# Graph layers kernel: attended values of the random-feature attention kept in columns instead of turned to rows and back

## Chip, cores and metric

The kernel runs on one core of a Trainium2 chip, as one launch. The metric is the device time in microseconds (us), the median of the runs of one kernel. A core has five engines with their own queues: TensorE (PE, matmul; its weight loads are listed as PEld), VectorE (DVE), ScalarE (ACT), GpSimd (POOL) and SyncE (SP, DMA issue). They wait for each other on semaphores that the kernel places by hand.

## Reference, cut to what matters

625 nodes with 512 features pass through two "mixing" layers (L = 0, 1) with random-feature attention, one graph layer with edge softmax (L = 2), and a routed expert layer. All is float32. The change touches only the attention of the two mixing layers, 8 heads of 64:

```python
def softmax_kernel(data, proj, is_query, eps=0.0001):
    data_dash = jnp.einsum('bhnd,md->bhnm', data * normalizer, proj)      # 256 features
    ...
    return ratio * (jnp.exp(data_dash - diag - m) + eps)
# per layer and head, q' and k' being these features:
context = k'.T @ [v, 1]                 # 256 x 65: the last column sums the keys
o       = (q' @ context)[:, 0:64] / (q' @ context)[:, 64]
x       = x + concat(o) @ Wo + bo       # then layer norm and the MLP 512 -> 2048 -> 512
```

## Kernel before, in words

**Tiling.** The nodes are T = 5 tiles of P = 125. A matrix is held "in rows" (125 partitions, 5 tiles, 512) or "in columns" (128 partitions = features of a block k, KD = 4 blocks, 625 nodes). Products with weights split both operands into a high and a low part and take three matmuls for each block (`rows_product`, L480). That needs the columns form of the data with its high part (`YHIGH`, made by ACT) and low part (`YLOW`, made by DVE, L1539). Columns are cut for this in `columns(0)` = nodes 0 to 374 and `columns(1)` = 375 to 624.

**PSUM.** Eight banks are two rings of four: RA is emptied by ACT, RV by DVE. PE fills a bank when the job four places before it in that ring has been drained.

**One head** h of a mixing layer, on PE (queue order is the order of the code): `context(h)` (L567, five products of `V1` and the key features, DVE copies the result out, L1739); `context_turned(h)` (L574, two transposes; DVE copies them to `CTX`, L1743); `attend(h)` (L585, 65 output rows: 64 values and the denominator, in two column parts; ACT copies each to `OCOL`, L1303); `attended_turned` (L593, five transposes back to rows; DVE takes the reciprocal of 5 denominators per partition, L1717, and multiplies 320 values, L1718, into `O`). Between them stand the query features of the next pair of heads (`features("qd", ...)`, L559), their maximum on DVE (`q_max`, L1683; `q_bias`, L1689), their exponential on ACT (`q_exp`, L1283), and their transposes (`queries_turned`, L639, which DVE copies out with an added constant, L1724). Keys are exponentiated two heads at a time on ACT (`k_exp`, L1290) and finished on DVE (`key_features`, L1728). After heads 1, 3 and 5 DVE also makes the low part of a weight chunk (`low_part`, L1545). For h even PE runs context, attended_turned(h-1), context_turned, queries_turned(h+1), attend(h), features; for h odd it runs features, context_turned, attended_turned(h-1), attend(h), queries_turned(h+1).

**After head 7** comes `attended_turned(7)`, then `O` in rows is turned to columns (`transposes("oT", ...)`, L466, 20 transposes in three forms), copied out by ACT (L1211, L1213, L1218) and DVE (L1534), its low part made (L1539), and only then the output product `x1` runs (L480, 12 matmuls for each of 5 tiles). For each tile DVE adds it to the stream (L1861) and computes the layer norm (L1517, L1518, ACT square root L1194, L1522, L1523). In layer 0 DVE first makes four edge tables (L1851 to L1854), which stand in its queue ahead of L1861.

Of the kernel before, what the change touches and what calls it, by code (L numbers as in the profile page):

```python
# [106 lines left out]
def gps_layer(nc, A, out):  # L107
    ctx = ExitStack()
    with ctx:
# [42 lines left out]
        spare = sb("spare", [P, 1])  # L152
        CTX = sb("CTX", [128, 2, 2, DH + 1])
        ident = sb("ident", [128, 128])
# [19 lines left out]
        NQ = sb("NQ", [P, H, T])  # L174
        REC = sb("REC", [P, 2, T])
        EDGEN = placed("EDGEN", [128, 5 * EB])
# [24 lines left out]
        YTFREE = YT[:, :, :].rearrange("p k n -> p (k n)")  # L201
        OCOL = YTFREE[0:DH + 1, 0:2 * N].rearrange("p (s n) -> p s n", s=2)
        CTXT = YTFREE[0:DH + 1, 2 * N:2 * N + 2 * NF].rearrange("p (s n) -> p s n", s=2)
# [9 lines left out]
        QPT = [TRB[:, s * 1250:(s + 1) * 1250] for s in range(2)]  # L213
        O = Z

# [50 lines left out]


        w_high, w_low, col_high, col_low = sem("w_high"), sem("w_low"), sem("col_high"), sem("col_low")
        hid_high, hid_low, agg_high, agg_low = sem("hid_high"), sem("hid_low"), sem("agg_high"), sem("agg_low")
# [136 lines left out]
        def col_form(tag, L):  # L406

            return 3 * L + (("y1", "y2") if L == GNN else ("y1", "oT", "y2")).index(tag)

# [4 lines left out]
        def z_of(tag, L):  # L414
            return ZG if (tag, L) == ("y2", GNN) else Z

# [18 lines left out]
        def _(pe):  # L435
# [21 lines left out]
            def transposes(tag, L, src, c):  # L457

                t0, t1 = FORMS[c]
                if tag != "oT":  # L460
                    wait(z_ready, z_count(tag, L, t1))
# [11 lines left out]

            def rows_product(job, chunk, t, high=YHIGH, low=YLOW):

                b = bank_for(RV, job)
                w = chunk % WSLOTS
                for k in range(KD):
# [3 lines left out]
                ins.then_inc(RV.filled, 1)  # L482

# [36 lines left out]
            for L in range(LAYERS):  # L520
# [27 lines left out]
                if L != GNN:  # L548
# [29 lines left out]
                    def attend(h):  # L578
                        ready(RV, ("qt", L, h, 2))
                        ready(RV, ("ctx", L, h))  # L580
                        for c in range(2):
                            n0, n1 = columns(c)
                            b = bank_for(RA, ("ocol", L, h, c))
                            for mh in range(2):
                                ins = pe.matmul(b[0:DH + 1, 0:n1 - n0], CTX[:, h % 2, mh, :], QPT[h % 2][:, mh * N + n0:mh * N + n1],  # L585
                                                start=(mh == 0), stop=(mh == 1))
                            ins.then_inc(act_filled, 1)

                    def attended_turned(h):
                        ready(RA, ("ocol", L, h, 1))  # L590
                        b = bank_for(RV, ("o", L, h))
                        for t in range(T):
                            ins = pe.transpose(b[0:P, t * (DH + 1):(t + 1) * (DH + 1)], OCOL[:, h % 2, t * P:(t + 1) * P],  # L593
                                               ident[0:DH + 1, 0:DH + 1])
                        ins.then_inc(vec_filled, 1)

# [51 lines left out]
                    for h in range(H):  # L648

                        wait(kp_ready, H * L + h + 1)  # L650
                        context(h)
                        if h % 2 == 0:
                            if h:
                                attended_turned(h - 1)
                            context_turned(h)
                            for i in range(3):
                                queries_turned(h + 1, i)
                            attend(h)
                            if h + 2 < H:
                                features("qd", QT, h // 2 + 1, 0)  # L660
                                features("qd", QT, h // 2 + 1, 1)
                        else:
                            if h + 1 < H:
                                features("qd", QT, h // 2 + 1, 2)
                            context_turned(h)
                            attended_turned(h - 1)
# [4 lines left out]
                    attended_turned(H - 1)  # L671
                    ready(RV, ("o", L, H - 1))
                else:
# [56 lines left out]
                if L != GNN:  # L730
                    transposes("oT", L, O, 0)
                    transposes("oT", L, O, 1)
                    transposes("oT", L, O, 2)
                for t in range(T):
                    if t >= T - 2:
                        transposes("y2", L, z_of("y2", L), t - (T - 2))
                    if L != GNN:
                        column_form_ready("oT", L, 0 if t < CHUNKS[0][1] else 1)
                        rows_product(("x1", L, t), c0 + 3, t)
                    else:  # L740
# [410 lines left out]
        def _(act):  # L1151
# [83 lines left out]
            for L in range(LAYERS):  # L1235
# [23 lines left out]
                if L != GNN:  # L1259
# [27 lines left out]
                    def k_exp(h):  # L1287
# [3 lines left out]
                        ins.then_inc(kexp_done, 1)  # L1291

                    q_exp(0, 0)
                    q_exp(0, 1)
# [4 lines left out]
                    for h in range(H):  # L1299
                        for c in range(2):  # L1300
                            n0, n1 = columns(c)
                            b = fill_of(("ocol", L, h, c))
                            nc.scalar.copy(OCOL[:, h % 2, n0:n1], b[0:DH + 1, 0:n1 - n0]).then_inc(act_drained, 1)  # L1303
                        if h % 2 == 0 and h + 2 < H:
                            for g in range(3):
                                q_exp(h // 2 + 1, g)
                        if h % 2 and h + 3 < H:
                            k_exp(h + 3)
                            k_exp(h + 4)
# [41 lines left out]
                if L != GNN:  # L1351
                    for c in range(3):
                        from_column_form("oT", L, c)
                begin_form("y2", L)
# [137 lines left out]
        def _(dve):  # L1492
# [115 lines left out]
            for L in range(LAYERS):  # L1608
# [55 lines left out]
                if L != GNN:  # L1664
# [48 lines left out]

                    def take_o(h):
                        b = fill_of(("o", L, h))
                        o = b[0:P, 0:T * (DH + 1)].rearrange("p (t e) -> p t e", t=T)
                        then(V.reciprocal(REC[:, h % 2, :], o[:, :, DH]))  # L1717
                        V.tensor_tensor(O[:, :, h * DH:(h + 1) * DH], o[:, :, 0:DH],  # L1718
                                        REC[:, h % 2, :].unsqueeze(2).to_broadcast([P, T, DH]), ALU.mult).then_inc(vec_drained, 1)

# [16 lines left out]
                    for h in range(H):  # L1737
# [3 lines left out]
                        def take_context():  # L1741
                            b = fill_of(("ctx", L, h))
                            V.tensor_copy(CTX[:, h % 2, :, :], b[:, 0:2 * (DH + 1)].rearrange("p (m e) -> p m e", m=2)).then_inc(vec_drained, 1)  # L1743

                        if h % 2 == 0:
                            if h:
# [22 lines left out]
                        if h in (1, 3, 5):  # L1769
                            low_part(WPER * L + {1: 3, 3: 4, 5: 5}[h])  # L1770
                    take_o(H - 1)
                else:
# [66 lines left out]
                    for j, t0, t1 in ((0, 0, T - 1), (1, T - 1, T)):  # L1839
                        wait(agg_high, j + 1)  # L1840
                        V.tensor_tensor(AGGLOW[:, :, t0 * P:t1 * P], AGG[:, :, t0 * P:t1 * P], AGGHIGH[:, :, t0 * P:t1 * P].bitcast(F32),
                                        ALU.subtract).then_inc(agg_low, 1)
                if L != GNN:
                    for c in range(3):
                        from_column_form("oT", L, c)
                        low_columns("oT", L, c)
                dve.wait_ge(vec_step, resid_step)
# [312 lines left out]
```

## Time and profile before

| | us |
|---|---|
| median of 3 runs (1120.95 to 1121.82) | 1121.58 |
| the profiled execution | 1122.31 |
| its span, first to last instruction | 1120.3 |
| PE busy | 1006.6 (90%) |
| DVE busy | 683.2 (61%) |
| ACT busy | 542.0 (48%) |
| mean granted TensorE clock | 0.977 |

Busy shares are means over all stages; the mixing layers' attention with the output product behind it lies at about 93 to 183 us (L = 0) and 395 to 484 us (L = 1). A row of the timeline gives start, duration, engine, line, operation, output and inputs, how many instructions the row holds, and in square brackets how long the engine stood idle before it and what it waited for. Durations of one instruction include its latency, so instructions that follow each other closely overlap.

### The profile page before, as it was taken

The page shows a single profiled execution, that of the slowest core. Times are in us where ns is not written, and L with a number is a line of the kernel's source. Part 1 is how long each engine was busy: PE and PEld are TensorE (multiplying, and loading weights), DVE is VectorE, ACT ScalarE, POOL GpSimd, SP SyncE. Part 2 cuts the span into 40 slices and gives each one's busy share as a digit, 9 for nine tenths or more (in the row PEclk, how much of TensorE's full clock was granted, in tenths as well). Part 3 has the DMA queues.
Part 4 walks back from the last instruction along what each step waited for, and adds up shares of the span by engine and source line. Part 5 has one row for each costly group of instructions (what it writes and reads, how often), then busy time and mean ns, then how long its engine had stood idle before and what let it go on. Part 6 is the DMA issues. An engine that isn't in the chain of part 4 may idle for free.

```text
span 1120.3 us, 15881 instructions
## 1 busy us (share of the span) xinstructions
PE 1006.6 (90%) x5995; PEld 751.4 (67%) x5995; DVE 683.2 (61%) x1282; ACT 542.0 (48%) x917; POOL 279.3 (25%) x237
## 2 busy tenths in 40 slices
PE   2889879799999999899999988989999898999893
PEld 2866557788878665588889866768888643444341
DVE  7766767767774678573445489958444772444344
ACT  2466534433425664263333479846332223666561
POOL 6102100044433445544441134310000050000004
PEclk9999999899999999999999999989999999999897
DMA  8995401132233121123336546122420786679925
GB/s 248 240 242 185 162 1 38 38 78 49 69 86 96 2 39 3 2 61 81 77 79 154 149 127 160 41 67 76 147 75 1 287 285 200 213 241 371 334 90 166
DMA packets 97627, 141.69 MB, mean 126 GB/s; under 512 B 47524, under 2 KB 47646, under 8 KB 96928
## 3 DMA queue, kind: packets, MB, share of 16 engines
q1 hardware_dynamic: 38942, 84.03, 22.0%
q0 software_dynamic: 49568, 40.52, 16.6%
q10 hardware_dynamic: 9042, 16.13, 4.6%
q8 instruction: 49, 0.80, 0.3%
q14 instruction: 26, 0.21, 0.1%
HBM read 111.58 MB, written 28.88 MB: 125 GB/s over the span
## 4 chain that ended last, share of the span: by engine, by line
PE 67%; DVE 15%; ACT 7%; issue 6%; DMA 2%; POOL 2%; ACTq 1%; SPq 1%; POOLq 0%; DVEq 0%
PE bank L491 20%; PE bank L780 14%; PE bank L480 6%; PE bank L893 5%; PE bank L559 2%; PE bank L907 2%; PE bank L684 2%; PE bank L585 2%; PE bank L696 2%; PE bank L708 2%; PE bank L818 2%; DMA EWS<-in_L_ffn_expert_w_dram 2%; DVE WLOW L1545 1%; PE bank L639 1%; ACT EXPB L1283 1%
## 5 line engine op out<-in xcount | busy, mean ns | idle before, releaser
L1074 POOL DMA_INDIRECT pair_table<-ATTRS,idx x80 | 168.0, 2100 | 303.1 <-DMA pair_table<-ATTRS,idx 201.9
L491 PE MATMUL bank<-YHIGH,WHIGH 128*128 128x314 f32 (+1 forms) x576 | 181.2, 315 | 12.3 <-DVE YLOW L1539 5.3
L491 PE MATMUL bank<-YHIGH,WLOW 128*128 128x314 f32 (+1 forms) x576 | 178.0, 309 | 0.0
L491 PE MATMUL bank<-YLOW,WHIGH 128*128 128x314 f32 (+1 forms) x576 | 178.0, 309 | 0.0
L491 PEld LDWEIGHTS bank<-YHIGH,WHIGH 128*128 128x128 f32 x576 | 110.6, 192 | 16.4 <-issue 11.4
L491 PEld LDWEIGHTS bank<-YLOW,WHIGH 128*128 128x128 f32 x576 | 110.3, 191 | 0.2
L491 PEld LDWEIGHTS bank<-YHIGH,WLOW 128*128 128x128 f32 x576 | 110.2, 191 | 0.0
L1359 ACT ACTIVATE ARENA<-bank,COLS 128x314 f32<-128x314 f32 (+1 forms) x96 | 49.6, 522 | 119.4 <-PE bank L491 119.3
L893 PE MATMUL bank<-EWS,ZB 128*64 x288 | 100.1, 490 | 3.1 <-issue 1.8
L780 PE MATMUL bank<-WHIGH,HTHIGH 128*125 128x512 f32 x240 | 96.2, 401 | 0.0
L780 PE MATMUL bank<-WHIGH,HTLOW 128*125 128x512 f32 x240 | 95.2, 397 | 0.0
L780 PE MATMUL bank<-WLOW,HTHIGH 128*125 128x512 f32 x240 | 95.2, 397 | 0.0
L1545 DVE TENSOR_TENSOR WLOW<-W,WHIGH 128x2048 fp32r<-128x2048 f32 x35 | 81.2, 2321 | 6.0 <-ACT WHIGH L1199 6.0
L1199 ACT CAST WHIGH<-W 128x2048 fp32r<-128x2048 f32 x36 | 68.2, 1909 | 32.3 <-DMA W<-in_L_mix_W_dram 14.8
L893 PEld LDWEIGHTS bank<-EWS,ZB 128*64 128x64 f32 x288 | 38.0, 137 | 56.2 <-issue 56.2
L895 PE MATMUL bank<-EW1B,ZB 128*64 128x384 f32 x216 | 73.0, 488 | 0.0
L1947 DVE TENSOR_TENSOR HTLOW<-ARENA,HTHIGH 128x625 fp32r<-128x625 f32 x48 | 38.3, 806 | 44.0 <-ACT HTHIGH L1383 44.0
L1922 DVE TENSOR_TENSOR MX<-bank,MX 125x512 f32<-125x512 f32 x40 | 27.4, 689 | 51.1 <-PE bank L780 51.1
L907 PE MATMUL bank<-EWS,PROJ 128*64 x108 | 52.0, 619 | 4.2 <-ACT PROJ L1474 4.2
L780 PEld LDWEIGHTS bank<-WHIGH,HTLOW 128*125 128x125 f32 x240 | 44.8, 187 | 11.6
L780 PEld LDWEIGHTS bank<-WHIGH,HTHIGH 128*125 128x125 f32 x240 | 44.9, 187 | 10.8
L780 PEld LDWEIGHTS bank<-WLOW,HTHIGH 128*125 128x125 f32 x240 | 44.9, 187 | 10.7
(345 smaller groups left out, 2136.8 us busy)
## 6 DMA issues: line engine op xcount, KB each, us to landing
EWS<-in_L_ffn_expert_w_dram SPq DMA_DIRECT2D x16, 1536.0 KB, 12.5
W<-in_L_mix_W_dram SPq DMA_DIRECT2D x16, 1024.0 KB, 5.4
EWS<-in_L_ffn_expert_w_dram SPq DMA_DIRECT2D x16, 768.0 KB, 14.7
pair_table<-zero POOLq DMA_DIRECT2D x5, 2441.4 KB, 45.0
ARENA<-pair_table POOLq DMA_DIRECT2D x5, 2187.5 KB, 11.4
W<-in_L_gnn_W_dram SPq DMA_DIRECT2D x8, 1024.0 KB, 5.3
YT<-turn_rows ACTq DMA_DIRECT2D x34, 194.0 KB, 5.4
slot_in<-zero POOLq DMA_DIRECT2D x18, 256.0 KB, 3.8
```

The costliest lines, as they stand in the source:

```text
L480: ins = pe.matmul(b[0:P, :], X[:, k, t * P:(t + 1) * P], Wp[:, w, k, :], start=(k == 0 and i == 0), stop=(k == KD - 1 and i == 2))
L491: ins = pe.matmul(b[:, 0:n], Wp[:, w, k, m * 128:(m + 1) * 128], X[:, k, n0:n0 + n], start=(k == 0 and i == 0), stop=(k == KD - 1 and i == 2))
L780: ins = pe.matmul(b[0:P, :], X[:, f % 8, t * P:(t + 1) * P], Wp[:, ch % WSLOTS, f % 4, :], start=(f % 4 == 0 and i == 0), stop=(f % 4 == 3 ...
L893: pe.matmul(H_BANK[s][half][0:BLOCK, 0:NI], x_a, EW1[:, bass.ds(slot, 1), k, half * NI:(half + 1) * NI], start=(k == 0), stop=(k == KD - 1))
L895: ins = pe.matmul(H_BANK[s][half][BLOCK:ROWS_TURN, 0:NI], x_b, EW1B[k][:, half * NI:(half + 1) * NI], start=(k == 0), stop=(k == KD - 1))
L907: pe.matmul(O_BANK[0:BLOCK, :], t_a, EW2[:, bass.ds(slot, 1), k, :], start=(k == 0), stop=(k == KI - 1))
L1074: pool.indirect_dma_start(out=pair_table[:, :], out_offset=bass.IndirectOffsetOnAxis(ap=idx[:, j:j + 1], axis=0), in_=VC[:, j, :], in_offs ...
L1199: nc.scalar.copy(WHIGH[:, c % WSLOTS, :, :], weight(c)).then_inc(w_high, 1)
L1359: nc.scalar.activation(HT[:, f % 8, n0 + skip:n0 + n], b[:, skip:n], ACT.Gelu, bias=col("b1", L, f))\
L1545: V.tensor_tensor(WLOW[:, c % WSLOTS, :, :], weight(c), WHIGH[:, c % WSLOTS, :, :].bitcast(F32), ALU.subtract)\
L1922: V.tensor_tensor(dst[:, t, :], b[0:P, :], dst[:, t, :], ALU.add).then_inc(vec_drained, 1)
L1947: V.tensor_tensor(HTLOW[:, f % 8, :], HT[:, f % 8, :], HTHIGH[:, f % 8, :].bitcast(F32), ALU.subtract).then_inc(hid_low, 1)
```

## The change

The product of `attend` now has 128 output rows. `CTX` is widened: for an even head its first 64 columns are the values and the other 64 all repeat the denominator column; for an odd head the halves are swapped. So 64 PSUM rows hold the attended values and 64 rows hold the same denominators, once for each feature. ACT copies the values to `OT` (columns form) and the denominators to `DENP`. DVE takes, for each pair of heads, the reciprocal of all of `DENP` (128 partitions x 625) and multiplies `OT` by it; ACT makes the high part (`OHIGH`), DVE the low part (`OLOW`). The turns to rows and back to columns are gone. The last pair is divided in two column parts. The output product begins with blocks 0 to 2 of its first two tiles and takes block 3 when that is ready. Z of the second layer norm moves to another buffer.

```diff
-        OCOL = YTFREE[0:DH + 1, 0:2 * N].rearrange("p (s n) -> p s n", s=2)
+        DENP = YTFREE[:, 0:2 * N].rearrange("p (s n) -> p s n", s=2)
+        CTX = YTFREE[:, 2 * N + 2 * NF:2 * N + 4 * NF].rearrange("p (s m e) -> p s m e", s=2, m=2)
-        O = Z
+        OT, OLOW, OHIGH = ZB[:, 0:KD * N].rearrange("p (k n) -> p k n", k=KD), AGGLOW, HTLOW[:, 0:KD, :]
+        ZA = ARENA[0:P, 7680:10240].rearrange("p (t d) -> p t d", t=T)
+        OT_PARTS = [(k, 0, N) for k in range(KD - 1)] + [(KD - 1, *columns(c)) for c in range(2)]
...
 PE, attend
-                                ins = pe.matmul(b[0:DH + 1, 0:n1 - n0], CTX[:, h % 2, mh, :], ...
+                                ins = pe.matmul(b[:, 0:n1 - n0], CTX[:, h % 2, mh, :], ...
-                    def attended_turned(h): ...          (and its calls)
 PE, output product
-                    transposes("oT", L, O, 0)
-                    transposes("oT", L, O, 1)
-                    transposes("oT", L, O, 2)
+                    begun = [bank_for(RV, ("x1", L, t)) for t in range(2)]
+                    wait(ot_low, ot_count(L, KD - 1))
+                    for t in range(2):
+                        rows_part(begun[t], c0 + 3, t, range(KD - 1), OHIGH, OLOW)
...
+                        wait(ot_low, ot_count(L, KD if t < CHUNKS[0][1] else KD + 1))
 ACT
+                    def ot_high_part(i):
+                        k, n0, n1 = OT_PARTS[i]
+                        wait(ot_ready, ot_count(L, i + 1))
+                        nc.scalar.copy(OHIGH[:, k, n0:n1], OT[:, k, n0:n1]).then_inc(ot_high, 1)
...
-                            nc.scalar.copy(OCOL[:, h % 2, n0:n1], b[0:DH + 1, 0:n1 - n0]).then_inc(act_drained, 1)
+                            nc.scalar.copy(DENP[at:at + DH, h // 2 % 2, n0:n1], b[den_at:den_at + DH, 0:n1 - n0])
+                            nc.scalar.copy(OT[at:at + DH, h // 2, n0:n1], b[at:at + DH, 0:n1 - n0]).then_inc(act_drained, 1)
                         (after q_exp:)
+                        if h % 2 == 0 and h:
+                            ot_high_part(h // 2 - 1)
 DVE
-                    def take_o(h): ...                   (and its calls)
+                    def ot_part(i):
+                        k, n0, n1 = OT_PARTS[i]
+                        wait(act_drained, RA.count(("ocol", L, 2 * k + 1, 0 if n1 < N else 1)))
+                        then(V.reciprocal(DENP[:, k % 2, n0:n1], DENP[:, k % 2, n0:n1]))
+                        V.tensor_tensor(OT[:, k, n0:n1], OT[:, k, n0:n1], DENP[:, k % 2, n0:n1], ALU.mult).then_inc(ot_ready, 1)
+                    def ot_low_part(i):
+                        k, n0, n1 = OT_PARTS[i]
+                        wait(ot_high, ot_count(L, i + 1))
+                        V.tensor_tensor(OLOW[:, k, n0:n1], OT[:, k, n0:n1], OHIGH[:, k, n0:n1].bitcast(F32), ALU.subtract).then_inc(ot_low, 1)
...
+                            V.tensor_copy(CTX[:, h % 2, :, at:at + DH], turned[:, :, 0:DH])
+                            V.tensor_copy(CTX[:, h % 2, :, den_at:den_at + DH], turned[:, :, DH:DH + 1].to_broadcast([128, 2, DH])).then_inc(vec_drained, 1)
                         if h % 2 == 0:
-                            if h:
-                                take_o(h - 1)
                             take_context()
                             for i in range(3):
                                 take_queries(h + 1, i)
+                            if h:
+                                ot_part(h // 2 - 1)
+                            if h + 2 == H:
+                                ot_low_part(0)
+                                ot_low_part(1)
                             if h + 2 < H:
                                 for g in range(2):
                                     q_max(h // 2 + 1, g)
                         else:
                             take_context()
-                            take_o(h - 1)
...
-                    take_o(H - 1)
+                    ot_low_part(2)
+                    ot_part(3)
+                    ot_part(4)
+                    ot_low_part(3)
+                    ot_low_part(4)
...
-                if L != GNN:
-                    for c in range(3):
-                        from_column_form("oT", L, c)
-                        low_columns("oT", L, c)
```

## Rows read from the trace of the kernel before

**Rows 1.** The page: busy us, share of the span, instructions.
```profile
PE 1006.6 (90%) x5995; PEld 751.4 (67%) x5995; DVE 683.2 (61%) x1282; ACT 542.0 (48%) x917; POOL 279.3 (25%) x237
```

**Rows 2.** Stretches: us, busy by engine, granted clock; heads 2 to 3 of layer 0.
```profile
110.30:127.20 16.90, 15.36 (x92) 10.08 (x91) 13.01 (x27) 11.09 (x26) 4.68 (x9) 1.00 0.78 308
```

**Rows 3.** Timeline of heads 2 and 3, layer 0.
```profile
114.14 0.34 PE L574 MATMUL bank<-ident,YT 65*128 65x65 f32 x2 [0.92 <-DVE YT L1739]
...
118.75 1.29 DVE L1683 TENSOR_REDUCE QM<-bank 125x2 f32<-125x512 f32 x2 [2.21 <-PE bank L559]
...
122.04 0.33 PEld L559 LDWEIGHTS bank<-PROJ,QK 64*125 64x125 f32 x4 [0.60 <-ACT EXPB L1283]
...
122.70 0.34 PE L574 MATMUL bank<-ident,YT 65*128 65x65 f32 x2
...
123.08 0.29 DVE L1743 COPY CTX<-bank 128x130 f32<-128x130 f32 x1 [0.73 <-PE bank L574]
123.42 0.19 PEld L585 LDWEIGHTS bank<-TRB,CTX 128*65 128x65 f32 x2
...
123.85 0.49 DVE L1718 TENSOR_TENSOR ZB<-bank,REC 125x320 f32<-125x320 f32 x1
...
124.26 0.75 DVE L1683 TENSOR_REDUCE QM<-bank 125x1 f32<-125x256 f32 x2
...
126.19 1.29 PE L639 MATMUL bank<-ident,EXPB 125*128 125x125 f32 x10 [0.45 <-ACT EXPB L1283]
```

**Rows 4.** Reciprocals and like-sized operations by line: ns least/median/most, starts, shape.
```profile
L1522 DVE RECIPROCAL rstd<-sd x25: 162/163/166, 172.2 to 876.8; 125x1 f32<-125x1 f32 x25
...
L1812 DVE RECIPROCAL rden<-rden x20: 165/165/166, 640.1 to 731.4; 125x2 f32<-125x2 f32 x20
...
L1571 DVE TENSOR_TENSOR rstd_z<-mv,rstd x1: 166/166/166, 10.4 to 10.4; 125x5 f32<-125x5 f32 x1
...
L2016 DVE RECIPROCAL TRB<-TRB x1: 189/189/189, 887.3 to 887.3; 125x5 f32<-125x5 f32 x1
```

**Rows 5.** Operations of the new sizes, by line.
```profile
L1947 DVE TENSOR_TENSOR HTLOW<-ARENA,HTHIGH x48: 795/806/815, 201.4 to 846.7; 128x625 fp32r<-128x625 f32 x48
...
L1383 ACT CAST HTHIGH<-ARENA x48: 712/715/718, 200.7 to 846.0; 128x625 fp32r<-128x625 f32 x48
...
L1303 ACT COPY YT<-bank x32: 363/419/467, 100.0 to 458.7; 65x375 f32<-65x375 f32 x16, 65x250 f32<-65x250 f32 x16
```

**Rows 6.** Timeline from head 7 of layer 0 to the first residual add.
```profile
154.41 0.42 DVE L1739 COPY YT<-bank 65x256 f32<-65x256 f32 x1 [3.32 <-PE bank L567]
...
155.61 2.32 PE L585 MATMUL bank<-TRB,CTX 128*65 128x375 f32 x8
...
157.12 0.47 ACT L1303 COPY YT<-bank 65x375 f32<-65x375 f32 x1 [4.51 <-PE bank L585]
...
165.15 0.79 PE L480 MATMUL bank<-WHIGH,YHIGH 128*125 128x512 f32 x1 [2.83 <-DVE YLOW L1539]
...
167.54 0.49 DVE L1851 CAST EXPB<-ATTRS 125x640 bf16<-125x640 f32 x1
...
170.19 0.68 DVE L1861 TENSOR_TENSOR MX<-bank,MX 125x512 f32<-125x512 f32 x1
```

**Rows 7.** The same in layer 1.
```profile
456.30 2.32 PE L585 MATMUL bank<-TRB,CTX 128*65 128x375 f32 x8
...
470.38 0.69 DVE L1861 TENSOR_TENSOR MX<-bank,MX 125x512 f32<-125x512 f32 x1 [2.06 <-PE bank L480]
```

**Rows 8.** Stretches: us, busy by engine and instructions, granted clock, DMA.
```profile
33.40:34.50 1.10, 1.10 (x8) 1.10 (x9) 1.10 (x3) 0.00 (x0) 0.15 (x1) 1.00 1.06 319
...
740.10:741.50 1.40, 1.40 (x4) 1.10 (x5) 0.39 (x1) 0.00 (x0) 0.00 (x0) 0.50 0.90 112
165.20:168.40 3.20, 3.20 (x8) 2.51 (x9) 2.49 (x5) 2.15 (x3) 0.00 (x0) 0.50 0.00 0
169.00:175.00 6.00, 6.00 (x28) 4.70 (x26) 5.06 (x11) 0.59 (x2) 0.00 (x0) 1.00 0.00 0
```

More of the change, by code:

```diff
@@ L152, in gps_layer @@
         spare = sb("spare", [P, 1])
-        CTX = sb("CTX", [128, 2, 2, DH + 1])
         ident = sb("ident", [128, 128])
@@ L174, in gps_layer @@
         NQ = sb("NQ", [P, H, T])
-        REC = sb("REC", [P, 2, T])
         EDGEN = placed("EDGEN", [128, 5 * EB])
@@ L265, in gps_layer @@
         smax_ready, sexp_done, p_ready = sem("smax_ready"), sem("sexp_done"), sem("p_ready")
+        ot_ready, ot_high, ot_low = sem("ot_ready"), sem("ot_high"), sem("ot_low")
         w_high, w_low, col_high, col_low = sem("w_high"), sem("w_low"), sem("col_high"), sem("col_low")
@@ L406, in col_form, with ot_count @@
         def col_form(tag, L):
-            return 3 * L + (("y1", "y2") if L == GNN else ("y1", "oT", "y2")).index(tag)
+            return 2 * L + ("y1", "y2").index(tag)
+        OT_PARTS = [(k, 0, N) for k in range(KD - 1)] + [(KD - 1, *columns(c)) for c in range(2)]
+        def ot_count(L, parts):
+            return len(OT_PARTS) * L + parts
         Z_ORDER = [("y1", 0), ("y2", 0), ("y1", 1), ("y2", 1), ("y1", 2), ("y2", 2), ("yf", 0)]
@@ L414, in z_of @@
         def z_of(tag, L):
-            return ZG if (tag, L) == ("y2", GNN) else Z
+            return Z if tag != "y2" else ZG if L == GNN else ZA
         def z_count(tag, L, tiles):
@@ L459, in transposes @@
                 t0, t1 = FORMS[c]
-                if tag != "oT":
-                    wait(z_ready, z_count(tag, L, t1))
+                wait(z_ready, z_count(tag, L, t1))
                 for k in range(KD):
@@ L472, in column_form_ready, with rows_part @@
                 wait(col_low, 3 * col_form(tag, L) + 2 + c)
-            def rows_product(job, chunk, t, high=YHIGH, low=YLOW):
-                b = bank_for(RV, job)
+            def rows_part(b, chunk, t, ks, high, low):
                 w = chunk % WSLOTS
-                for k in range(KD):
+                for k in ks:
                     for i, (X, Wp) in enumerate(high_low(high, low, WHIGH, WLOW)):
@@ L481, in rows_product @@
                                         start=(k == 0 and i == 0), stop=(k == KD - 1 and i == 2))
-                ins.then_inc(RV.filled, 1)
+                return ins
+            def rows_product(job, chunk, t, high=YHIGH, low=YLOW):
+                rows_part(bank_for(RV, job), chunk, t, range(KD), high, low).then_inc(RV.filled, 1)
             def columns_product(ring, job, chunk, m, c):
@@ L584, in attend @@
                             for mh in range(2):
-                                ins = pe.matmul(b[0:DH + 1, 0:n1 - n0], CTX[:, h % 2, mh, :], QPT[h % 2][:, mh * N + n0:mh * N + n1],
+                                ins = pe.matmul(b[:, 0:n1 - n0], CTX[:, h % 2, mh, :], QPT[h % 2][:, mh * N + n0:mh * N + n1],
                                                 start=(mh == 0), stop=(mh == 1))
                             ins.then_inc(act_filled, 1)
[L589 to L595, printed above, removed]
                     ready(RV, ("proj",))
@@ L652, in _ @@
                         if h % 2 == 0:
-                            if h:
-                                attended_turned(h - 1)
                             context_turned(h)
@@ L665, in _ @@
                             context_turned(h)
-                            attended_turned(h - 1)
                             attend(h)
@@ L670, in _ @@
                                     queries_turned(h + 1, i)
-                    attended_turned(H - 1)
-                    ready(RV, ("o", L, H - 1))
                 else:
@@ L737, in _ @@
                     if L != GNN:
-                        column_form_ready("oT", L, 0 if t < CHUNKS[0][1] else 1)
-                        rows_product(("x1", L, t), c0 + 3, t)
+                        wait(ot_low, ot_count(L, KD if t < CHUNKS[0][1] else KD + 1))
+                        if t < 2:
+                            rows_part(begun[t], c0 + 3, t, range(KD - 1, KD), OHIGH, OLOW).then_inc(RV.filled, 1)
+                        else:
+                            rows_product(("x1", L, t), c0 + 3, t, OHIGH, OLOW)
                     else:
@@ L1302, in _ @@
                             b = fill_of(("ocol", L, h, c))
-                            nc.scalar.copy(OCOL[:, h % 2, n0:n1], b[0:DH + 1, 0:n1 - n0]).then_inc(act_drained, 1)
+                            at, den_at = DH * (h % 2), DH * (1 - h % 2)
+                            nc.scalar.copy(DENP[at:at + DH, h // 2 % 2, n0:n1], b[den_at:den_at + DH, 0:n1 - n0])
+                            nc.scalar.copy(OT[at:at + DH, h // 2, n0:n1], b[at:at + DH, 0:n1 - n0]).then_inc(act_drained, 1)
                         if h % 2 == 0 and h + 2 < H:
@@ L1351, in _ @@
                 if L != GNN:
-                    for c in range(3):
-                        from_column_form("oT", L, c)
+                    for c in range(2):
+                        ot_high_part(KD - 1 + c)
                 begin_form("y2", L)
@@ L1712, in _ @@
                     q_bias(0, 4, T, 1)
[L1714 to L1719, printed above, removed]
+                    def ot_part(i):
[7 more added lines that the diff above has]
+                        V.tensor_tensor(OLOW[:, k, n0:n1], OT[:, k, n0:n1], OHIGH[:, k, n0:n1].bitcast(F32), ALU.subtract).then_inc(ot_low, 1)
                     def take_queries(h, i):
@@ L1742, in take_context @@
                             b = fill_of(("ctx", L, h))
-                            V.tensor_copy(CTX[:, h % 2, :, :], b[:, 0:2 * (DH + 1)].rearrange("p (m e) -> p m e", m=2)).then_inc(vec_drained, 1)
+                            turned = b[:, 0:2 * (DH + 1)].rearrange("p (m e) -> p m e", m=2)
+                            at, den_at = DH * (h % 2), DH * (1 - h % 2)
+                            V.tensor_copy(CTX[:, h % 2, :, at:at + DH], turned[:, :, 0:DH])
+                            V.tensor_copy(CTX[:, h % 2, :, den_at:den_at + DH], turned[:, :, DH:DH + 1].to_broadcast([128, 2, DH])).then_inc(vec_drained, 1)
                         if h % 2 == 0:
-                            if h:
-                                take_o(h - 1)
                             take_context()
@@ L1842, in _ @@
                                         ALU.subtract).then_inc(agg_low, 1)
-                if L != GNN:
-                    for c in range(3):
-                        from_column_form("oT", L, c)
-                        low_columns("oT", L, c)
                 dve.wait_ge(vec_step, resid_step)
```

## Prediction

> **What bounds the kernel now.** I read the page first. PE is busy for 90% of the span and DVE for 61% [rows 1], which says that PE's work counts on average, not who ends a wait in this stage. So I cut out one pair of heads: 16.90 us, in which PE is busy 15.36 and DVE 13.01 [rows 2]. Both have little left. Then I read the timeline of that pair for its waits. PE waits 0.92 us for DVE's copy of the context, because DVE is still at a weight chunk's low part; DVE then has one real hole, 2.21 us, before it can take the maxima of the next query features; in the odd head PE waits 0.45 us for the exponentials, which waited for DVE's maxima, which stood behind the division of the head before [rows 3]. The loop is a ring through all three engines, and DVE is in most of its links. Last I read the tail: from the last attend (155.61) to the output product (165.15) PE does transposes and waits, 2.83 us at the end, and the first residual add comes at 170.19, 14.58 us after that attend; in layer 1 it is 470.38 - 456.30 = 14.08 [rows 6, 7].
>
> **The change, part by part, for one layer.**
>
> *The turns that go, inside the loop.* In even heads the five transposes back lay within PE's wait for DVE (the 0.92 us remain after them): nothing is gained. In odd heads attend started at 123.42, right after them. The copy of CTX, which it needs too, started at 123.08 and took 0.29 [rows 3]. It is now two copies of 128 elements; the second adds some 0.20 us, so attend starts 0.2 later, not earlier. What is gained is the division's place on DVE: the maxima that started at 124.26 start at about 123.57, so the exponentials end 0.69 earlier. PE then is the later one: it waited 0.45 us and now comes 0.2 later, so each pair gains 0.25 us.
>
> *Attend itself.* The moving columns stay the same, so only the weight load grows from 65 to 128 columns. The load of 0.19 us for two is short beside the matmuls [rows 3, 6]; I take 0 and at most 0.05 us per head.
>
> *ACT.* Each ocol copy (0.42 us) becomes two, and three 0.72 us high parts join [rows 5]. In the even heads ACT waits for DVE's bias anyway; in the odd heads they delay only key exponentials that are needed a pair later. I take 0, with up to 1 us per layer at the other end.
>
> *The reciprocal, which decides.* Before, one instruction took 5 denominators per partition; now it takes 625. The trace has no wide reciprocal. It has three narrow ones: 1 element 163 ns, 2 elements 165, 5 elements 189, while a product of 5 elements takes 166 [rows 4]. From 2 to 5 elements that is 24 ns for 3 elements, 8 ns each; a multiply of 625 takes 806 ns, some 1 ns per element [rows 5]. Taken on, 625 elements cost 0.165 + 623 x 0.008 = 5.2 us (5.3 with rounding up to 8.3). Bounds: from below 0.81 us, if it runs like the multiply and the 24 ns are a fixed cost; a middle reading gives the 23 ns above the product of 5 as an extra of 4.6 ns per element, with its own 1 ns 5.6, so 3.7 us. I take 5.3, since the slope between two medians that vary by 1 ns is the nearest row.
>
> The Trainium skill speaks for both ends in one page. VectorE: DVE Perf Modes, section "Walkthrough: the 8-slice pipeline in each mode", says that the 1x mode is the fallback for everything and gives a result per cycle, by which a reciprocal of 625 would cost about what the multiply does; the same section says that Reciprocal is an iterative divide with a repeat count of 8, by which an estimate is 625 x 8 / 0.96 GHz = 5.2 us. The slope of the trace agrees with the second.
>
> *Heads 2 to 5.* A division is 5.3 + 0.8 + 0.05 for the wait between = 6.15 us on DVE, put ahead of the maxima. The hole there is 2.21 us, so the maxima, the exponentials behind them, the third part of the query features, the context copy (queued behind the maxima) and attend come 3.95 us later. Less 0.25: +3.7 us per pair, twice: +7.4. Pair 0/1 has no division: -0.25.
>
> *Heads 6 and 7.* After the queries DVE was idle for 3.32 us [rows 6]. Now it does a division and two low parts (2 x 0.8): 7.75 us. Head 7's context copy is 4.45 late, attend another 0.2: +4.65.
>
> *The tail.* Call the start of the last attend S. ACT's copy of the first part starts at S + 1.5 [rows 6]; with two copies it is done at S + 2.35. Then DVE: 375 elements: reciprocal 3.25, multiply 0.55; 250 elements: 2.2 and 0.42; two waits 0.1: S + 8.85. Low parts 0.55 and 0.42: S + 9.8. PE meanwhile does 18 matmuls of the begun tiles at 0.23 us until S + 6.5 and waits for the low part of block 3 to S + 9.4. In layer 0 the four edge tables (170.19 - 167.54 = 2.65 us) stand in DVE's queue before the add, so the add is at S + 12.45, against 14.58 before: -2.1. In layer 1 the add is set by PE's last three matmuls at about S + 10.6, against 14.08: -3.5. Everything behind the add is a chain through DVE of the same length as before. If the half clock after the wait returns, it is no worse than before.
>
> *The clock.* At 165.15 PE came out of 2.83 us idle and the granted clock was 0.50 (1.2 GHz) for over 3 us: 8 matmuls in 3.20 us where later 28 ran in 6.00; at 740 it was 0.50 too, at 33.4, after a like wait, 1.00 [rows 8]. In the changed kernel PE stands idle about 4.1 us in heads 3 and 5 and 5 us in head 7, each longer than any of these. I take the fall: about 1.0 us more on features and attend per pair, 1.3 on the last attend: +3.3 per layer. The other end is 0.
>
> *Sum.* Layer 0: -0.25 + 7.4 + 4.65 - 2.1 = +9.7; layer 1: +8.3; clock 2 x 3.3 = 6.6. Together +24.6 us. The profiled execution took 1122.3 (span 1120.3), so 1146.9; the median of the runs is 0.7 lower, so 1146.
>
> **The rivals.**
>
> *A, my forecast: wide reciprocals cost about 8 ns per element and the clock falls.* 1146. Chance 0.58. Its own range is 1138 to 1153.
>
> *B, the same, but the clock holds or the price is lower.* Without the fall 1140. At 5.6 ns per element a division is 1.6 us shorter; it counts three times and once more in the tail, so 4 x 1.6 = 6.4 per layer, 12.8 both: 1133, or 1127 if the clock holds too. Chance 0.26.
>
> *C, the other side: the wide reciprocal runs like the multiply.* Then a division is 1.65 us and fits in the 2.21 us hole; in head 6 1.65 + 1.6 fits in 3.32. Each pair gains 0.25 (three of them), the last attend loses 0.2. In the tail DVE is done at S + 5.3; layer 0 adds at S + 7.95 (-6.6), layer 1 at S + 7.5, when PE has finished the first tile (-6.6). Per layer -7.15, together -14.3: 1107. For it speaks that one-element and two-element reciprocals cost no more than other small operations [rows 4]; against it the step at five. Chance 0.13. The 1x rule of the Trainium skill (VectorE: DVE Perf Modes, the section named above) is this rival's.
>
> *D, no change.* A layer's loss without the clock is four times the price r of a wide reciprocal less a constant: from the sum, 4r - 11.5 in layer 0 and 4r - 12.9 in layer 1. It is zero at r = 3.05 us, 4.6 ns per element. No row lies there. Chance 0.03.
>
> **How the numbers follow.** About 0.2% of the time (2.2 us) is what can be told from no change here. Slower is A and B, 0.84; same D, 0.03; faster C, 0.13. The forecast is A's. The range must leave out no more than 0.2: it leaves out C and D (0.16) and the cheapest corner of B, and reaches from 1130 to 1154 (A with 1 us more of ACT per layer and two further waits of a few us).
>
> **What would show it.** In the profile of the changed kernel: reciprocals of 128x625 with a mean of 5.2 to 5.4 us (3.3 and 2.2 for the last two), 30 us of DVE a layer where there was almost none; no idle DVE before the maxima in heads 2 and 4, PE idle some 4 us before L559's third part and 5 before head 7's turn; a granted clock of 0.5 behind these; the first residual add 12.5 and about 10.6 us after the last attend. I am wrong if the reciprocal of 625 takes under 3 us (then C), if the clock stays at 1.00 (then 1140), or if the two copies per ocol part hold back PSUM banks in the even heads.

## The result: 1.4% slower, and the profile after

| | before | changed |
|---|---|---|
| median of 4 runs, us | 1121.7 (1120.95 to 1123.3) | 1137.75 (1135.87 to 1138.1) |
| ratio to before, 95% interval | | 1.0138 (1.012 to 1.0155) |
| span of the profiled execution | 1120.3 | 1135.8 |
| DVE busy / PE busy | 683.2 / 1006.6 | 710.8 / 1002.2 |
| mean granted TensorE clock | 0.977 | 0.970 |

The forecast was 1146 in 1130 to 1154: the direction is right and the range holds the time; the size is 8 us too high, and the time lies just below the likeliest case's own 1138 to 1153.

PE lost 120 matmul instructions and 4.4 us of work, DVE gained 27.6 us. The page (busy us, share, instructions), as in [rows 1]:

```profile
PE 1002.2 (88%) x5875; PEld 749.4 (66%) x5875; DVE 710.8 (63%) x1278; ACT 553.6 (49%) x929; POOL 280.5 (25%) x237
```

The new operations by line (ns least/median/most, starts, shapes):

```profile
L1727 DVE RECIPROCAL YT<-YT x10: 1710/4052/4056, 117.4 to 482.9; 128x625 f32<-128x625 f32 x6, 128x375 f32<-128x375 f32 x2, 128x250 f32<-128x250 f32 x2
L1728 DVE TENSOR_TENSOR ZB<-ZB,YT x10: 419/810/812, 121.5 to 484.7; 128x625 f32<-128x625 f32 x6, 128x375 f32<-128x375 f32 x2, 128x250 f32<-128x250 f32 x2
L1297 ACT CAST HTLOW<-ZB x10: 400/712/716, 129.0 to 485.1; 128x625 fp32r<-128x625 f32 x6, 128x375 fp32r<-128x375 f32 x2, 128x250 fp32r<-128x250 f32 x2
```

A reciprocal of 625 takes 4.05 us, five times the product behind it. The timeline of heads 2 and 3 in layer 0, which answers to [rows 3]:

```profile
115.07 0.34 PE L583 MATMUL bank<-ident,YT 65*128 65x65 f32 x2 [1.41 <-DVE YT L1753]
...
117.39 4.05 DVE L1727 RECIPROCAL YT<-YT 128x625 f32<-128x625 f32 x1
...
121.48 0.81 DVE L1728 TENSOR_TENSOR ZB<-ZB,YT 128x625 f32<-128x625 f32 x1
122.20 1.28 DVE L1693 TENSOR_REDUCE QM<-bank 125x2 f32<-125x512 f32 x2
...
125.51 0.87 PE L568 MATMUL bank<-PROJ,QK 64*125 64x256 f32 x4 [2.44 <-ACT EXPB L1284]
126.31 0.48 PE L583 MATMUL bank<-ident,YT 65*128 65x65 f32 x2
126.83 0.29 DVE L1759 COPY YT<-bank 128x128 f32<-128x128 f32 x1 [1.42 <-PE bank L583]
127.04 0.28 DVE L1760 COPY YT<-bank 128x128 f32<-128x128 f32 x1
127.24 0.74 DVE L1693 TENSOR_REDUCE QM<-bank 125x1 f32<-125x256 f32 x2
127.37 4.53 PE L594 MATMUL bank<-TRB,YT 128*128 128x375 f32 x8 [0.58 <-DVE YT L1760]
...
131.70 1.75 PE L640 MATMUL bank<-ident,EXPB 125*128 125x125 f32 x10
```

The maxima at 122.20 have no hole in front of them any more: it was 2.21 us, and the division takes 4.8. What follows is the second loss. The attend of head 3 takes 4.53 us, where it took 2.3, and the granted clock is at its half level (0.50, 1.2 GHz) while it runs (stretch, busy by engine, then granted clock; the last row is head 7):

```profile
120.00:123.00 3.00, 3.00 (x18) 1.66 (x14) 2.96 (x4) 0.00 (x0) 0.00 (x0) 1.00 0.00 0
125.50:128.70 3.20, 2.61 (x8) 1.43 (x9) 1.83 (x6) 1.75 (x6) 0.00 (x0) 0.56 0.00 0
129.00:132.00 3.00, 3.00 (x8) 2.00 (x8) 0.65 (x1) 1.70 (x5) 0.00 (x0) 0.50 0.03 5
...
167.40:170.70 3.30, 2.70 (x6) 1.65 (x7) 1.21 (x3) 0.00 (x0) 0.00 (x0) 0.50 0.02 5
```

The tail of layer 0, as [rows 6], and two rows of layer 1, as [rows 7]:

```profile
165.51 1.52 DVE L1733 TENSOR_TENSOR AGGLOW<-ZB,HTLOW 128x625 fp32r<-128x625 f32 x2
...
167.41 0.48 PE L583 MATMUL bank<-ident,YT 65*128 65x65 f32 x2 [3.36 <-DVE YT L1753]
...
168.48 4.53 PE L594 MATMUL bank<-TRB,YT 128*128 128x375 f32 x8 [0.58 <-DVE YT L1760]
171.38 0.46 ACT L1310 COPY YT<-bank 64x375 f32<-64x375 f32 x1 [5.04 <-PE bank L594]
...
172.36 2.50 DVE L1727 RECIPROCAL YT<-YT 128x375 f32<-128x375 f32 x1 [3.21 <-ACT ZB L1311]
...
178.04 0.50 PE L485 MATMUL bank<-WHIGH,HTLOW 128*125 128x512 f32 x1 [0.42 <-DVE AGGLOW L1733]
...
180.98 0.68 DVE L1880 TENSOR_TENSOR MX<-bank,MX 125x512 f32<-125x512 f32 x1
...
476.04 4.53 PE L594 MATMUL bank<-TRB,YT 128*128 128x375 f32 x8 [0.58 <-DVE YT L1760]
...
486.66 0.69 DVE L1880 TENSOR_TENSOR MX<-bank,MX 125x512 f32<-125x512 f32 x1 [0.69 <-PE bank L485]
```

Where the 16 us come from, by the starts of the attends, of the first residual add and of the MLP's first matmul:

| stretch, us | L = 0 before | after | L = 1 before | after |
|---|---|---|---|---|
| attend 0 to attend 2 | 16.90 | 16.50 | 16.97 | 16.57 |
| attend 2 to attend 4 | 17.64 | 22.61 | 16.90 | 20.38 |
| attend 4 to attend 6 | 16.91 | 20.69 | 16.91 | 20.44 |
| attend 6 to attend 7 | 5.67 | 8.86 | 5.67 | 8.86 |
| attend 7 to first add | 14.58 | 12.50 | 14.08 | 10.62 |
| first add to MLP | 13.42 | 13.97 | 13.70 | 13.56 |
| difference | | +10.0 | | +6.2 |

The rows from attend 0 to the first add are what the change touches. Together they are 142.2 us before and 158.0 after, +15.8.

### The profile page after: what moved, and what is told of

The parts are those of the page before. It is cut to its first block, busy times and chain, and to the rows that moved or that the text cites. A ratio compares the mean times of both kernels' runs of the same rounds, so it can differ in the third digit from the quotient of the medians.

```text
span 1135.8 us, 15639 instructions
## 1 busy us (share of the span) xinstructions
PE 1002.2 (88%) x5875; PEld 749.4 (66%) x5875; DVE 710.8 (63%) x1278; ACT 553.6 (49%) x929; POOL 280.5 (25%) x237
## 4 chain that ended last, share of the span: by engine, by line
PE 61%; DVE 19%; ACT 6%; issue 6%; DMA 4%; POOL 2%; SPq 1%; ACTq 1%; POOLq 0%; DVEq 0%
PE bank L500 18%; PE bank L781 14%; PE bank L894 5%; PE bank L485 4%; DVE YT L1727 3%; PE bank L594 3%; PE bank L908 2%; PE bank L568 2%; PE bank L680 2%; DVE WLOW L1555 2%; PE bank L692 2%; DVE TRB L1738 2%; PE bank L819 2%; DMA W<-in_L_gnn_Wo_dram 2%; PE bank L704 1%
## 5 line engine op out<-in xcount | busy, mean ns | idle before, releaser
L568 PE MATMUL bank<-PROJ,QK 64*125 64x256 f32 x320 | 44.8, 399 | 16.1 <-ACT EXPB L1284 9.8
L594 PE MATMUL bank<-TRB,YT 128*128 128x375 f32 (+1 forms) x128 | 48.2, 531 | 4.7 <-DVE YT L1760 4.7
## 6 DMA issues: line engine op xcount, KB each, us to landing
EWS<-in_L_ffn_expert_w_dram SPq DMA_DIRECT2D x16, 1536.0 KB, 13.4
EWS<-in_L_ffn_expert_w_dram SPq DMA_DIRECT2D x16, 768.0 KB, 14.6
```

Of the source, the lines that this page charges most:

```text
L568: ins = pe.matmul(two[e][0:P, m0:m0 + NF], x[r0:r0 + DH, hp, t * P:(t + 1) * P], PROJ[r0:r0 + DH, L % 2, e, :], start=True, stop=True)
L594: ins = pe.matmul(b[:, 0:n1 - n0], CTX[:, h % 2, mh, :], QPT[h % 2][:, mh * N + n0:mh * N + n1], start=(mh == 0), stop=(mh == 1))
```

## Experiments

The runs after the first pair were on three other chips, where the kernel before varied more (1118.97 to 1126.71 in 17 runs, 1122.07 to 1127.05 in 7, 1116.69 to 1128.77 in 23). So ratios are given, each to the kernel before on the same chip, and beside them the start of the router's first MAX8, which comes before the experts: 887.8 before and 903.8 after. The start of the router is one profiled execution's and also holds what varied ahead of the attention: attend 0 of layer 0 began at 98.49 before and between 99.8 and 100.3 in all later profiles but one. So the narrower measure is added, attend 0 to the first add of both layers: 142.2 before, 158.0 after.

**1. The reciprocal made as cheap as a product.**
```diff
-    then(V.reciprocal(DENP[:, k % 2, n0:n1], DENP[:, k % 2, n0:n1]))
+    then(V.tensor_tensor(DENP[:, k % 2, n0:n1], DENP[:, k % 2, n0:n1], DENP[:, k % 2, n0:n1], ALU.mult))
```


> The changed kernel with each reciprocal of the denominators replaced by a product of the same size (DENP times itself, same engine, same place), so the division itself is left out of the computation. Theory 1 (the wide reciprocal, 4.05 us for 625 on VectorE, is what costs): each becomes 0.81 us and fits the hole ahead of the query maxima; the time falls below the kernel before, to 1107 (1104 to 1111). Theory 2 (the wider attend product, the doubled copies of ScalarE and VectorE and the wait that they add are what costs): three quarters of the loss stay, 1130 or more.

Ratio 0.9832 (0.9804 to 0.9859), median 1103.8. The rows of the replaced line and of the router:
```profile
L1727 DVE TENSOR_TENSOR YT<-YT x10: 410/800/802, 117.6 to 453.6; 128x625 f32<-128x625 f32 x6, 128x375 f32<-128x375 f32 x2, 128x250 f32<-128x250 f32 x2
...
L2038 DVE MAX8 TRB<-TRB x5: 158/161/178, 875.4 to 875.8; 125x8 f32<-125x16 f32 x5
```
The router is reached 28.4 us before the changed kernel and 12.4 us before the old one. Theory 2 falls: with everything else of the change in place, the loss is a gain. Of the 1.7% the last part isn't the change's: from the router to the end it is 225.7 us against 232.5 before and 232.0 after. The undivided values send other rows through the router; that this shortens the experts is argued, not shown. With the usual end the time would be some 1110 to 1111 (an estimate), at the upper end of theory 1's range. From attend 0 to the first add both layers take 128.3 us, 13.9 less than before, against 14.3 of rival C.

**2. Half of the columns.**
```diff
+    then(V.reciprocal(DENP[:, k % 2, n0:n0 + (n1 - n0) // 2], DENP[:, k % 2, n0:n0 + (n1 - n0) // 2]))
```


> The changed kernel with the reciprocal taken over half of each part's columns only (312 of 625, 187 of 375, 125 of 250); the other half stays undivided. A reciprocal of 312 is 2.1 us by the slope of 6.2 ns per element. Theory 1 with the prediction's line 4r - 11.5 and 4r - 12.9 per layer gives -3.1 and -4.5, so 1114 (1111 to 1118), if VectorE stays just inside its holes and the TensorE clock holds. If instead the cost goes evenly with the reciprocal's length, it lies in the middle of the changed kernel and the product kernel, 1122.

Ratio 0.9864 (0.9843 to 0.9885), median 1108.0, with the same short end behind the router (226.0 us).
```profile
L1727 DVE RECIPROCAL YT<-YT x10: 934/2093/2095, 122.1 to 462.9; 128x312 f32<-128x312 f32 x6, 128x187 f32<-128x187 f32 x2, 128x125 f32<-128x125 f32 x2
...
L2038 DVE MAX8 TRB<-TRB x5: 158/158/178, 883.3 to 883.7; 125x8 f32<-125x16 f32 x5
```
The price is a line: 2.09 us for 312, 4.05 for 625, so 6.3 ns per element. The router comes 4.5 us earlier than before; the prediction's line, 4r - 11.5 and 4r - 12.9 for a reciprocal of r us, gave 7.6. But this profile lost some 4.5 us ahead of the attention: ScalarE waited 7.37 us for a weight's DMA:
```profile
86.52 1.91 ACT L1200 CAST WHIGH<-W 128x2048 fp32r<-128x2048 f32 x1 [7.37 <-DMA W<-in_L_mix_W_dram]
```
Attend 0 then began at 104.56 instead of 100.0. The profiled execution was also the slowest of the four (1111.07; the others 1107.3 to 1108.4). From attend 0 to the first add both layers take 133.7 us, 8.5 less than before, which is the line's 7.6 within 1 us. With the usual end the median would be some 1114 to 1115 (an estimate), where theory 1 had 1114 and an even cost 1122. So the product of 0.80 us and the reciprocals of 2.09 and 4.05 us move this stretch by -13.9, -8.5 and +15.8: 4.2 us per us of reciprocal while VectorE's holes still take up part of it, 12.4 per us then. The prediction's line has 8 per us; the next experiment shows what the rest is.

**3. TensorE kept at work.**
```diff
-                        for t in range(T):
+                        for t in list(range(T)) * (2 if h in (3, 5, 7) else 1):
                             ins = pe.matmul(b[0:DH + 1, 0:NF], V1[:, t, h, :], KP[:, h, t, :], start=(t == 0), stop=(t == T - 1))
```


> The changed kernel with the context product of heads 3, 5 and 7 computed twice in a row (ten instructions of 0.23 us more, 2.3 us of TensorE), in the stretch in which TensorE otherwise stands idle for VectorE. Theory 1 with the clock: the half clock behind these waits costs about 2 us on the attend of heads 3 and 5 and 1.4 on head 7 in each layer; the extra work keeps the granted clock at 1.00 there and the time falls by 8 to 10 us to 1128 to 1130. Rival: the slow attends are hidden behind VectorE or ScalarE, and the time stays at 1137 to 1139.

Ratio 1.0068 (1.0045 to 1.0091), median 1130.4 (1128 to 1130 foreseen), eight runs. Heads 3 and 4 of layer 0, the router, and two stretches with the granted clock:
```profile
120.88 4.53 PE L576 MATMUL bank<-ARENA,V 125*65 125x256 f32 x20
...
127.25 2.37 PE L594 MATMUL bank<-TRB,YT 128*128 128x375 f32 x8 [0.58 <-DVE YT L1760]
...
134.99 0.34 PE L583 MATMUL bank<-ident,YT 65*128 65x65 f32 x2 [2.15 <-DVE YT L1753]
...
136.47 3.73 PE L594 MATMUL bank<-TRB,YT 128*128 128x375 f32 x8
...
L2038 DVE MAX8 TRB<-TRB x5: 158/158/178, 896.0 to 896.4; 125x8 f32<-125x16 f32 x5
...
125.00:132.00 7.00, 6.14 (x33) 4.14 (x32) 5.36 (x14) 5.76 (x15) 0.39 (x1) 1.00 0.98 369
132.00:142.00 10.00, 7.85 (x40) 5.27 (x38) 9.54 (x10) 5.10 (x13) 0.00 (x0) 0.83 0.04 14
```
60 instructions more, and the kernel is 0.7% faster than the changed one (1.0138 to 1.0068): the granted clock stays at 1.00 through head 3, whose attend is back from 4.53 to 2.37 us. The router is reached 7.8 us earlier. Attend 0 to the first add takes 148.8 us, 9.2 less than in the changed kernel and 6.6 more than before. So the clock's share is 8 to 9 us. The clock was not held everywhere: the attend of head 4 in layer 0 ran at half clock here (3.73 us) and not in the changed kernel (2.27). With the clock held the step from 2.09 to 4.05 us costs 15.1 us, 7.7 per us, and that is the line's 8.

**4. The output product not begun in parts.**
```diff
-                    wait(ot_low, ot_count(L, KD - 1))
+                    wait(ot_low, ot_count(L, KD + 1))
```


> The changed kernel with one part undone: the output product isn't begun before all five parts of the divided values are ready. Theory: in the changed kernel the last part is ready 9.9 us after the last attend begins, and TensorE did 18 of the 60 matmuls (4.2 us) by then; without them the first residual add comes after twelve matmuls instead of six, and TensorE stands idle for some 5 us ahead and pays half clock: 3 to 4 us later per layer, 1144 (1142 to 1147) where the changed kernel takes 1138. Rival: the add is set by VectorE's queue anyway (edge tables in layer 0) and starting early is worth under 1 us per layer: 1138 to 1140.

Ratio 1.0236 (1.0198 to 1.0273), median 1150.9: 1.0% above the changed kernel, 11 us, more than either theory said.
```profile
175.94 0.76 PE L485 MATMUL bank<-WHIGH,HTLOW 128*125 128x512 f32 x1 [5.54 <-DVE AGGLOW L1733]
...
179.91 0.63 PE L485 MATMUL bank<-WHIGH,HTLOW 128*125 128x512 f32 x1
...
182.82 0.40 PE L485 MATMUL bank<-WHIGH,HTLOW 128*125 128x512 f32 x1
...
183.73 0.69 DVE L1880 TENSOR_TENSOR MX<-bank,MX 125x512 f32<-125x512 f32 x1 [5.28 <-PE bank L485]
...
174.00:179.00 5.00, 3.06 (x7) 2.46 (x8) 4.30 (x8) 1.68 (x2) 0.00 (x0) 0.50 0.00 0
179.00:182.00 3.00, 3.00 (x9) 2.29 (x8) 0.00 (x0) 0.00 (x0) 0.00 (x0) 0.55 0.00 0
```
The attend of head 7 begins at 165.87 here, the add 17.86 us later (12.50 in the changed kernel); 16.9 against 10.6 in layer 1, so 5.4 and 6.3 us. Not all of that is the early start. The edit keeps the order in which blocks 0 to 2 of both begun tiles stand ahead of block 3 of the first, so the add waits for 21 matmuls after the wait, not for the twelve of the expectation. The nine of the second tile (from 179.91 to 182.82, and 492.65 to 494.76 in layer 1) took 2.9 and 2.1 us. Less these, and it is an estimate, the early start is worth 2.5 and 4.2 us, near the 3 to 4 foreseen: part of the product done while VectorE divides, and full clock behind it instead of half.

**5. The other way round: the begun product without the wide division.** The kernel before, with narrow reciprocals and the turn to rows; each finished block is turned to columns inside the loop (PE's queue, shortened).
```diff
+                        if h in (4, 6):
+                            block_turned(h // 2 - 2)      # five transposes, copied out and made high by ACT
+                        if h == H - 1:
+                            block_turned(2)
...
-                    attended_turned(H - 1)
-                    transposes("oT", L, O, 0) ... (1) ... (2)
+                    begin(0, (0, 1)); attended_turned(H - 1); begin(0, (2,)); begin(1, (0,))
+                    block_turned(3)
+                    begin(1, (1, 2)); begin(2, (0, 1, 2))
```


> One part of the change alone: the kernel before, with its turn to rows and its narrow reciprocals (5 elements), but each finished block of two heads is turned to columns inside the loop (blocks 0, 1, 2 at heads 4, 6, 7), and the output product is begun with blocks 0 to 2 of three tiles while block 3 is finished. Theory: the loop keeps its length (the five transposes fall into TensorE's wait for VectorE at heads 4 and 6), and the first residual add comes 3.5 us earlier in each layer: 1114 to 1116. Rival: the transposes and the extra ScalarE copies lengthen the loop by about what the tail gains: 1120 to 1123.

Ratio 0.9992 (0.9967 to 1.0018), ten runs from 1114.6 to 1129.7; once more, with twelve runs:

> The kernel of rows and parts once more, beside the one with the early tables on the same chip. Its profile reached the router 5.0 us earlier than before, but ten timed runs went from 1114.6 to 1129.7. Theory: TensorE stands idle for 4.1 us ahead of the second layer norm's transposes, and whether the clock falls behind that differs from run to run; the ratio to before comes out between 0.994 and 1.000, with slower runs at a lower mean clock. Rival: the spread was that of the chip; then it is 0.993 to 0.996 with a spread like that of the kernel before.

0.9974 (0.9949 to 1.0). In the first profile the loop has its old length (attend 0 to attend 7 is 57.12 us in both), the first add comes 10.44 us after the last attend, and the router at 882.8, 5.0 us early. TensorE stands idle behind that:
```profile
157.43 2.32 PE L593 MATMUL bank<-TRB,CTX 128*65 128x375 f32 x8
...
167.87 0.68 DVE L1915 TENSOR_TENSOR MX<-bank,MX 125x512 f32<-125x512 f32 x1
...
173.31 1.52 PE L471 MATMUL bank<-ident,ZB 125*128 125x125 f32 x8 [4.10 <-DVE ZB L1572]
```
Slower runs do have the lower mean clock (1113.3 at 0.981, 1125.4 at 0.975), but so have those of the kernel before (1116.7 at 0.983, 1127.3 at 0.977). The two ratios say a gain of 0.1 and 0.3%, and both intervals reach 1, so it is hardly told from none. The theory's mechanism held (the loop kept its length, the add came 4.1 and 3.6 us earlier), its time did not: 1121.0, not 1114 to 1116. In both profiles attend 0 to the first add is 7.8 and 7.7 us shorter than before, and the way from the add to the MLP is longer, 14.0 and 14.9 us in the first and 14.7 and 14.9 in the second against 13.4 and 13.7, which takes back 1.7 and 2.5. The rest of what differs from run to run stays open.

**6. The same with the edge tables moved into head 6 and tile 2 begun with one block.**
```diff
                             if h in (4, 6):
                                 ot_low_part(h // 2 - 2, 0, N, 1, 2)
+                            if L == 0 and h == 6:
+                                (the four operations of the edge tables, unchanged)
...
-                    begin(2, (0, 1, 2))
+                    begin(2, (0,))
```


> The kernel of rows and parts, with two more edits: the four edge tables of layer 0 (2.65 us of VectorE) go into VectorE's idle time at head 6, and the third tile is begun with block 0 only, so that block 3 of tile 0 comes 1.4 us earlier in TensorE's queue. Theory: the first residual add comes 8.7 us after the last attend instead of 10.5 in both layers, and the chain through VectorE behind it keeps its length: 3 to 4 us less in the profile than the kernel of rows and parts (span 1112.9), so 1110. Rival: the add is not what sets the end behind it, or head 7's context copy waits for the tables in layer 0: no change, 1114 or more.

Ratio 0.9914 (0.9886 to 0.9943), median 1113.96.
```profile
157.31 2.32 PE L593 MATMUL bank<-TRB,CTX 128*65 128x375 f32 x8
...
166.41 0.69 DVE L1915 TENSOR_TENSOR MX<-bank,MX 125x512 f32<-125x512 f32 x1 [1.23 <-PE bank L484]
```
The add comes 9.1 us after the last attend in both layers (8.7 foreseen), and the router at 879.2. The profile's span is 3.4 us shorter than that of experiment 5, as foreseen. Once more, with twelve runs:

> The kernel of rows and parts with early tables and a shorter start of tile 2, again on the same chip. Theory: 0.989 to 0.994 of before, and below the kernel of rows and parts by 3 us or more. Rival: the first result was luck of four runs and both kernels agree within 2 us.

0.9947 (0.992 to 0.9973), median 1117.3, beside 1120.4 for the kernel of experiment 5 on the same chip. This version is faster than the kernel before, by 0.9% and 0.5%, and so faster than the changed one. Over the kernel of experiment 5 it has 3.1 us; with twelve runs each, from 1110.1 to 1126.4 and from 1113.3 to 1125.4, that is likely and not certain. Which of the two edits brings it was not separated.

## Why the prediction was right, and where its sizes were off

- **What decides.** Right: the wide reciprocal on VectorE turns a gain into a loss (experiment 1).
- **Its price.** The term was mis-sized: 5.3 us foreseen, 4.05 measured, 6.3 ns per element where the slope from 2 to 5 elements gave 8. The two readings of [rows 4], 5.6 and 8 ns, lie on either side, and the middle one (3.7 us) was nearer. By the prediction's own count, four times per layer, 1.25 us too much is 10 us. The Trainium skill had both ends (VectorE: DVE Perf Modes, section "Walkthrough: the 8-slice pipeline in each mode"). The 1x mode's one result per cycle does not hold for the reciprocal here: 4.05 us against 0.81 for the product of the same size. The Trainium skill's sentence on the iterative divide with a repeat count of 8 is nearer, but the prediction's estimate of eight cycles per element made from it (5.2 us) is too high. At the 0.96 GHz that the same page of the Trainium skill gives under "Specifications", 4.05 us x 0.96 GHz / 625 is an estimate of 6.2 cycles.
- **Odd heads.** Right: the second copy starts 0.21 us after the first, attend follows it, and a pair without a division gains 0.40 us (0.25 foreseen).
- **The waits, with the clock held.** Experiment 3 tests the sum without its clock term; the foreseen figures here are the prediction's less 1.25 us for the price. A pair with a division loses 2.1 us in layer 1 (2.45), head 6 to 7 loses 3.0 (3.40), and the tail gains 3.4 in layer 0 and 4.8 in layer 1 (3.35 and 4.75). The two pairs of layer 0 lose 2.3 and 3.1, the second with a half clock of its own. With the price put right, the waits came out within 0.4 us but for that one.
- **Heads 2 to 5, as they came.** The two pairs lose 8.75 us in layer 0 and 7.0 in layer 1, against 7.4 + 2.0 with the clock.
- **Head 6 to 7.** +3.19 against 4.65; 1.25 of the 1.46 us between them is the reciprocal's.
- **Tail.** -2.1 and -3.5 foreseen, -2.08 and -3.46 measured, and that they agree is luck. The reciprocals are 1.25 us shorter, and the last attend's half clock, which the prediction booked apart at 1.3 us, falls into this stretch and takes the gain back: its first part is out after 2.9 us instead of 1.5.
- **The clock.** It fell as foreseen, behind a wait of 2.44 us in heads 3 and 5 (4.1 foreseen) and 3.36 before head 7 (5 foreseen). It costs 7.8 us at the router and 9.2 in the attention by experiment 3, against 6.6. I had 1.0 us per pair; attend of head 3 lost 2.2 in layer 0 and 1.4 in layer 1. On the last attend it was 1.3, as foreseen.
- **The sum.** With the measured r the prediction's line gives 4 x 4.05 - 11.5 = 4.7 and 3.3 us, with its 6.6 for the clock 14.6, so 1136; measured 1137.75. The likeliest case was too high by its price, partly made up by a clock term that was too small; the truth lies between cases A and B, nearer to B's corner at 1133.
- **Rival C** was worked out as -14.3; with a cheap reciprocal it is -13.9 from attend 0 to the first add. **Rival D's** break-even of 3.05 us lies, by a line through experiments 2 and 3 (2.09 at -8.5, 4.05 at +6.6), at 3.2 with the clock held.

## What to carry to other kernels

Repeating a value over rows to save a transpose also repeats what is done to it; look for the operation whose cost goes with elements per partition, here 5 against 625. Where the trace has only narrow instances, their slope gives the order of the price and no more than that, so work out the break-even first. A single profile holds chance events ahead of the stretch that was changed (4.5 us in experiment 2), so compare the stretch itself. And split a change that joins two ideas: beginning the product in parts was worth some 7 us inside the changed kernel (an estimate from experiment 4), and can be had without the wide division, though there the time fell by 0.1 to 0.3% alone and by 0.5 to 0.9% with the further edits of experiment 6.

## What the runs showed of the hardware that I had not expected

- The reciprocal on VectorE costs 6.3 ns per element (312: 2.09 us, 625: 4.05 us), while five elements cost 24 ns more than two, 8 ns for each of the last three.
- An idle stretch of 2.44 us, with busy TensorE before it, was followed by half clock (0.50 to 0.56 granted) for the attend of head 3. Ten superfluous matmul instructions in that stretch kept it at 2.37 us instead of 4.53; over both layers 60 such instructions made the kernel 0.7% faster.
- The length of the wait alone did not decide it. Ahead of head 4 in layer 0, TensorE of the changed kernel waited 2.08 us and ran on at full clock; in experiment 3 it waited 2.15 us at the same place, and the attend behind it took 3.73 us at half clock (its rows stand there). The rows of the changed kernel:
```profile
137.69 0.34 PE L583 MATMUL bank<-ident,YT 65*128 65x65 f32 x2 [2.08 <-DVE YT L1753]
...
138.93 2.27 PE L594 MATMUL bank<-TRB,YT 128*128 128x375 f32 x8
```
